# Other order of the last four GEMMs, and the last output quadrant finished in pieces

### What does this kernel compute?

```python
mod = (silu(c) @ wmod).reshape(16, 6, 1, 1024)
sa, ca, ga, sb, cb, gb = (mod[:, i] for i in range(6))
ga, gb = (sign(g) * max(abs(g), 0.25) for g in (ga, gb))     # sign(0) = 1

h = layernorm(x) * (1 + ca) + sa
h = h @ w_in.T + b_in                                         # GEMM 1
y_t = sigmoid(a) * y_(t-1) + b * h_t                          # scan over the tokens
x = x + ga * (y @ w_out.T + b_out)                            # GEMM 2
h = layernorm(x) * (1 + cb) + sb
x = x + gb * tanh(h @ weight @ aux_weight1 @ aux_weight2 + bias)   # GEMM 3
```

### What does the change do?

The list of GEMMs ends in (1,7), (2,7), (3,6), (3,7) instead of (1,7), (3,6), (2,7), (3,7). Chunk 7's x2 goes to XA, since XC still holds chunk 6's x2 when (2,7) writes; after (1,7), instead of after (2,7), the program makes all that the next GEMM needs before it goes on (LATE), and the last LayerNorm is placed in (3,6) as those before are placed in (1,k). In (3,7) the last quadrant is evicted, put through tanh, scaled and added to x2 in four pieces; x2 is read back from the output into XR for this, and each piece goes out with a plain store. In every GEMM that has an early LayerNorm, ScalarE squares the last quadrant after the first of the four CP2 copies and not after all four.

```diff
-for _k in range(1, NCH):
+for _k in range(1, NCH - 1):
     SEQ += [(1, _k), (3, _k - 1), (2, _k)]
-SEQ += [(3, NCH - 1)]
+SEQ += [(1, NCH - 1), (2, NCH - 1), (3, NCH - 2), (3, NCH - 1)]
-LATE = (0, NG - 2)
+LATE = (0, NG - 4)
 def ln_early(n):
-    t, k = SEQ[n]
-    if t == 1 and k >= 1:
-        return 2 * k
+    if n > 1 and SEQ[n - 1][0] == 2:
+        k = SEQ[n - 1][1]
+        return LN_LAST if k == NCH - 1 else 2 * k + 2
     return 1 if n == 1 else None
...
+        def x2_of(k):
+            return XA if k == NCH - 1 else XC
...
+            def xr_last():
+                sy.wait_ge(s_add, NCH)
+                sy.wait_ge(s_sto[RES_Q[3]], 16 * NCH)
+                sy.dma_start(out=XR[:], in_=out_h[NCH - 1, RES_Q[3]]).then_inc(s_xr, 16)
+            def store_last(m):
+                sy.wait_ge(s_fin, m + 1)
+                sy.dma_start(out=out_h[NCH - 1, RES_Q[3], :, m], in_=XA[:, G3_PLACE[3], m]
+                             ).then_inc(s_end, 16)
...
-                        for i in range(4):
+                        for i in range(3 if n == NG - 1 else 4):
                             add_out(n, i)
...
+            def fin_last():
+                ve.wait_ge(s_xr, 16 * (NCH + 1))
+                pl = G3_PLACE[3]
+                for m in range(4):
+                    ve.wait_ge(s_tanh, 3 * NCH - 1 + m + 1)
+                    ve.scalar_tensor_tensor(XA[:, pl, m], XA[:, pl, m], MOD[:, 40 + m, 0:1],
+                                            XR[:, m], ALU.mult, ALU.add).then_inc(s_fin, 1)
...
-                if n == 0:
+                if late:
                     scan(n, 1)
                     scan(n, 2)
                     evict(n, EV11)
                     scan(n, 3)
-                if late and t == 2:
-                    evict(n, EV11)
-                    add(n)
-                    sums(LN_LAST, 1)
-                    sums(LN_LAST, 2)
-                    sums(LN_LAST, 3)
-                    variance(LN_LAST)
-                    rstd(LN_LAST)
-                    for i in range(4):
-                        apply(LN_LAST, i)
...
                 elif le is not None:
-                    copies(n, CP2)
+                    copies(n, CP2, 0, 1)
                     square(le, 3)
+                    copies(n, CP2, 1, 4)
                     hi(n, 3)
...
-            tanh(NG - 1, EV11)
             scale(NG - 1, 2)
-            scale(NG - 1, 3)
+            tanh_last()
```

More of the change, by code:

```diff
@@ L51 @@
 G3_PLACE = [1, 3, 0, 2]
+LN_LAST = 2 * NCH - 1
 def ln_early(n):
-    t, k = SEQ[n]
-    if t == 1 and k >= 1:
-        return 2 * k
+    if n > 1 and SEQ[n - 1][0] == 2:
+        k = SEQ[n - 1][1]
+        return LN_LAST if k == NCH - 1 else 2 * k + 2
     return 1 if n == 1 else None
@@ L72 @@
 MOD_G2 = {(0, 1): 22, (0, 3): 23}
-LN_LAST = 2 * NCH - 1
 def mm_cnt(n, o, m):
@@ L182, in build_program @@
         s_scl = sem("s_scl")
+        s_fin = sem("s_fin")
+        s_end = sem("s_end")
         s_oac = [sem(f"s_oac{i}") for i in range(4)]
@@ L198, in build_program @@
         s_af = sem("s_af")
+        def x2_of(k):
+            return XA if k == NCH - 1 else XC
         def src_of(n):
-            return {1: XA, 2: YB, 3: XC}[SEQ[n][0]]
+            t, k = SEQ[n]
+            return x2_of(k) if t == 3 else (XA, YB)[t - 1]
         def t_src(n, o):
@@ L207, in ln_src @@
         def ln_src(l):
-            return XA if (l == 0 or (l % 2 == 1 and l != LN_LAST)) else XC
+            return XA if of_x(l) else x2_of(chunk_of(l))
         def of_x(l):
-            return ln_src(l) is XA
+            return l == 0 or (l % 2 == 1 and l != LN_LAST)
         def chunk_of(l):
@@ L226, in aff_idx @@
         def aff_idx(l):
-            return 0 if ln_src(l) is XA else 24
+            return 0 if of_x(l) else 24
         def src_ln(n):
@@ L312, in store @@
                 q = RES_Q[i]
-                sy.dma_start(out=out_h[k, q], in_=XC[:, q]).then_inc(s_sto[q], 16)
+                sy.dma_start(out=out_h[k, q], in_=x2_of(k)[:, q]).then_inc(s_sto[q], 16)
             sy.dma_start(out=vecs[:], in_=vec_h).then_inc(s_vec, 16)
@@ L366, in sync_program @@
                     if o == 0 and pt == 2 and n - 1 not in LATE:
-                        store(k - 1, 1)
-                        store(k - 1, 3)
-                        store(k - 1, 2)
+                        kp = SEQ[n - 1][1]
+                        store(kp, 1)
+                        store(kp, 3)
+                        store(kp, 2)
                     if n == 0 and o in (0, 2, 4, 6):
@@ L386, in sync_program @@
                             store(k, 0)
[L387 to L390, removed]
+                    if n == NG - 1 and o == 3:
+                        xr_last()
+            for m in range(4):
+                store_last(m)
             for q in range(4):
                 sy.wait_ge(s_sto[q], 16 * NCH)
-                sy.wait_ge(s_oac[q], 16 * NCH)
+                sy.wait_ge(s_oac[q], 16 * (NCH - (1 if q == G3_PLACE[3] else 0)))
+            sy.wait_ge(s_end, 64)
         def pool_program(gp):
@@ L425, in add_x @@
                     gp.wait_ge(s_ev, ev_cnt(n, (EV22, EV12)[i], 3))
-                gp.dma_start(out=XC[:, RES_Q[i]], in_=x_h[k, RES_Q[i]],
+                gp.dma_start(out=x2_of(k)[:, RES_Q[i]], in_=x_h[k, RES_Q[i]],
                              accum_op=ALU.add).then_inc(s_acc[i], 16)
@@ L432, in add_out @@
                 gp.wait_ge(s_sto[RES_Q[i]], 16 * (k + 1))
-                gp.dma_start(out=out_h[k, RES_Q[i]], in_=XC[:, G3_PLACE[i]],
+                gp.dma_start(out=out_h[k, RES_Q[i]], in_=src_of(n)[:, G3_PLACE[i]],
                              accum_op=ALU.add).then_inc(s_oac[G3_PLACE[i]], 16)
@@ L459, in pool_program @@
                         add_x(n, i)
-                    if k == NCH - 1:
-                        spread(LN_LAST)
         def tensor_program(te):
@@ L556, in tensor_program @@
                                 te.wait_ge(s_row, chunk_of(le) + 1)
-                            if m == 3 and n == NG - 1:
-                                te.wait_ge(s_row, NCH)
                         elif o == 3:
@@ L583, in tensor_program @@
                         mod_step(g)
-                if t == 2 and n in LATE:
-                    te.wait_ge(s_ev, ev_cnt(n, EV11, 3))
-                    stats(LN_LAST, W[3])
         def vector_program(ve):
@@ L669, in evict @@
                 q = RES_Q[i]
-                if t == 2 and k >= 1:
+                if t == 2 and 1 <= k < NCH - 1:
                     ve.wait_ge(s_oac[q], 16 * k)
@@ L675, in evict @@
                     if t == 3:
-                        ve.tensor_tensor(XC[:, G3_PLACE[i], m], ps[m][:], sv[:, m],
+                        ve.tensor_tensor(src_of(n)[:, G3_PLACE[i], m], ps[m][:], sv[:, m],
                                          ALU.add).then_inc(s_ev, 1)
                     else:
-                        dst = YB if t == 1 else XC
+                        dst = YB if t == 1 else x2_of(k)
                         ve.scalar_tensor_tensor(dst[:, q, m], ps[m][:], res_scale(n, i, m)[0],
@@ L706, in add @@
                 ve.wait_ge(s_ev, ev_cnt(n, EV11, 3))
-                ve.tensor_tensor(XC[:, RES_Q[3]], XC[:, RES_Q[3]], XR[:],
+                X = x2_of(k)
+                ve.tensor_tensor(X[:, RES_Q[3]], X[:, RES_Q[3]], XR[:],
                                  ALU.add).then_inc(s_add, 1)
+            def fin_last():
+                ve.wait_ge(s_xr, 16 * (NCH + 1))
+                pl = G3_PLACE[3]
+                for m in range(4):
+                    ve.wait_ge(s_tanh, 3 * NCH - 1 + m + 1)
+                    ve.scalar_tensor_tensor(XA[:, pl, m], XA[:, pl, m], MOD[:, 40 + m, 0:1],
+                                            XR[:, m], ALU.mult, ALU.add).then_inc(s_fin, 1)
             def sums(l, i):
@@ L761, in apply @@
                     ve.wait_ge(s_xq[q], 16 * (chunk_of(l) + 2))
-                if X is XC:
-                    k = NCH - 1 if l == LN_LAST else (l - 2) // 2
-                    ve.wait_ge(s_sto[q], 16 * (k + 1))
+                if not of_x(l):
+                    ve.wait_ge(s_sto[q], 16 * (chunk_of(l) + 1))
                 mark(ve.tensor_tensor(X[:, q], X[:, q],
@@ L930, in vector_program @@
                     apply(le, 3)
+                elif late and le is not None:
+                    apply(le, 2)
+                    apply(le, 3)
                 if n == 0:
@@ L974, in vector_program @@
             evict(NG - 1, EV11)
+            fin_last()
         def scalar_program(sc):
@@ L1071, in c21 @@
                     if t == 3:
-                        a = sc.activation(XC[:, G3_PLACE[2], m], Z[m][:], AF.Tanh,
+                        a = sc.activation(src_of(n)[:, G3_PLACE[2], m], Z[m][:], AF.Tanh,
                                           scale=1.0, bias=bias)
                     else:
-                        a = sc.activation((YB if t == 1 else XC)[:, 2, m], Z[m][:], AF.Identity,
```

(13 more changed lines are left out.)

### What did one profiled run look like?

How to read it: one execution, slowest core, us unless ns; L and a number is a source line. 1 busy time by engine, 2 the same in 40 slices (tenths; PEclk the granted TensorE clock), 3 DMA queues, 4 the chain that set the end, 5 groups by cost and what they waited for, 6 DMA issues and landing times.

```text
span 2213.0 us, 27240 instructions; the slowest of 8 cores (2208.8 to 2213.0 us)
## 1 busy us (share of the span) xinstructions
PE 1975.7 (89%) x9769; PEld 918.4 (42%) x9952; DVE 1521.0 (69%) x1123; ACT 1221.6 (55%) x1423; POOL 94.1 (4%) x140
## 2 busy tenths in 40 slices
PE   6776886499999999999999999999999999999175
PEld 2333443344444444444444444444444444444032
DVE  4424556268976897779777977796779677963651
ACT  4344543255576557655765576557656765554243
POOL 0000000100000000000000000000000000000000
PEclk9888997599999999999999999999999999999588
DMA  9784378356658765876587658665876587348414
GB/s 307 265 276 161 134 266 266 114 165 197 228 163 206 222 230 162 207 219 234 165 212 209 241 160 214 205 244 159 211 212 239 161 206 219 120 133 193 150 57 95
DMA packets 63715, 433.02 MB, mean 196 GB/s; under 512 B 7616, under 2 KB 7872, under 8 KB 14048
## 3 DMA queue, kind: packets, MB, share of 16 engines
q1 hardware_dynamic: 45792, 330.47, 43.9%
q0 software_dynamic: 17792, 100.80, 20.0%
HBM read 341.99 MB, written 89.26 MB: 195 GB/s over the span
## 4 chain that ended last, share of the span: by engine, by line
PE 79%; DMA 8%; DVE 5%; issue 3%; ACT 3%; SPq 0%; POOL 0%; ACTq 0%; DVEq 0%; POOLq 0%
PE z L469 15%; PE z L472 15%; PE z L467 14%; PE w L469 12%; PE w L472 11%; PE w L467 11%; DMA ws_d<-SS 3%; DMA XR<-wmod 3%; DMA SV<-a1t 1%; DMA ws_d<-SQ 1%; PE z L493 1%; DVE SQ L721 1%; ACT SQ L1127 1%; DVE OR L640 1%; PE w L503 0%
## 5 line engine op out<-in xcount | busy, mean ns | idle before, releaser
L469 PE MATMUL z<-OR,WR 128*128 128x512 bf16 x1662 | 636.1, 383 | 61.0 <-DVE OR L640 55.8
L467 PE MATMUL z<-OR,WR 128*128 128x512 bf16 x1592 | 608.4, 382 | 21.5 <-DVE OR L606 21.4
L469 PE MATMUL w<-OR,WR 128*128 128x512 bf16 x1278 | 488.6, 382 | 9.8 <-DVE WR L600 5.6
L467 PE MATMUL w<-OR,WR 128*128 128x512 bf16 x1225 | 467.8, 382 | 8.6 <-ACT MOD L1009 8.5
L472 PE MATMUL z<-OR,WR 128*128 128x512 bf16 x1634 | 425.8, 381 | 1.6
L472 PE MATMUL w<-OR,WR 128*128 128x512 bf16 x1258 | 327.2, 381 | 1.2
L467 PEld LDWEIGHTS z<-OR,WR 128*128 128x128 bf16 x1664 | 164.1, 99 | 279.0 <-issue 87.7
L640 DVE TENSOR_TENSOR OR<-YB,OR 128x2048 bf16<-128x2048 f32 x48 | 109.9, 2290 | 204.4 <-ACT OR L1049 204.4
L469 PEld LDWEIGHTS z<-OR,WR 128*128 128x128 bf16 x1664 | 164.0, 99 | 198.0 <-issue 6.3
L472 PEld LDWEIGHTS z<-OR,WR 128*128 128x128 bf16 x1664 | 163.6, 98 | 198.8 <-issue 4.4
L467 PEld LDWEIGHTS w<-OR,WR 128*128 128x128 bf16 x1280 | 125.9, 98 | 169.4 <-issue 21.9
(11 more groups left out here) (127 smaller groups left out, 2033.1 us busy)
## 6 DMA issues: line engine op xcount, KB each, us to landing
WR<-ws_d SPq DMA_DIRECT2D x168, 1024.0 KB, 6.8
SQ<-xt SPq DMA_DIRECT2D x32, 1024.0 KB, 8.1
XA<-x SPq DMA_DIRECT2D x32, 1024.0 KB, 15.7
out<-XC SPq DMA_DIRECT2D x32, 1024.0 KB, 12.4
out<-XC POOLq DMA_DIRECT2D x32, 1024.0 KB, 14.0
XR<-wmod POOLq DMA_DIRECT2D x48, 512.0 KB, 5.6
XC<-x POOLq DMA_DIRECT2D x24, 1024.0 KB, 11.1
SS<-mr_d POOLq DMA_DIRECT2D x16, 1024.0 KB, 7.3
```

Of the source, the lines that this page charges most:

```text
L467: te.matmul(ps[:], WR[:, wslot, 0, kk, c], OR[:, oslot, 0, kk, :], start=(first and kk == 0), stop=False, skip_group_check=True)
L469: te.matmul(ps[:], WR[:, wslot, 0, kk, c], OR[:, oslot, 1, kk, :], start=False, stop=False, skip_group_check=True)
```

### What were the times without the change?

| | |
|---|---|
| time, median of 3 runs | 2225.36 us (2222.97 to 2588.22) |
| the profiled execution | 2214.5 us; span of its slowest core 2213.0 us |
| spans of the cores, granted clock | 2208.8 to 2213.0 us, 0.950 to 0.953 |
| PE busy | 1975.7 us, 89% of the span |
| DVE busy | 1521.0 us, 69% |
| ACT busy | 1221.6 us, 55% |
| mean HBM traffic | 195 GB/s over the span |
| ACT high half of an operand from YB (L1049), mean | 1897 ns |
| DVE low half of an operand from YB (L640), mean | 2290 ns |
| last four accumulating output stores, issue to landing | 8.2 to 11.2 us, median 8.9 |
| WR loads of 1 MB from 2050 us on, median to landing | 4.8 us |

### What did the forecast say?

TensorE was taken to bound nearly the whole run, though not where the change acts. From 2225.4 us, 38 for the stop and 10 for the tail were subtracted, giving 2177; most likely 2178 us, range 2168 to 2191.

### Faster or slower?

Run time went down by 2.6%.

The kernel after took 2165.33 and 2166.85 us against 2223 to 2225 us before; its ratio to before is 0.9741 (95% interval 0.9712 to 0.9769), 57.6 us less by the ratio, with 51 to 64 by the interval. The median of all its executions, 2190.85 us, isn't used here, since two of the four were disturbed on one die.

A forecast was written before the change was run, and what follows sets the result against it.

The forecast's parts named there:

- The base of the sum: Time of the kernel before from which the forecast subtracted its two savings: 2225.4 us.
- the stop before the last GEMM: Between the last chunk's second GEMM and (3,7): TensorE's 60.2 us idle gives way to 22.2, so 38 us are saved.
- the new stop: Between (1,7) and (2,7): TensorE idle from 1910.2 to 1932.4 us, 22.2 us, while four scans and operand halves are made.
- the half clock after either stop: At TensorE's restart after the old or new gap: half clock costs about the same, so no term in the sum.
- I expect no new stop: In (3,6): the last LayerNorm runs through it without stopping TensorE, VectorE spared a scan, ScalarE given some 6 us more.
- The route to a slower kernel: Before the last GEMM: a late LayerNorm brings back the 60 us gap beside the new one, 2237 us; chance of slower 0.02.
- The tail: After the last matmul: 23.4 us falls to about 13, 10 saved, by finishing the last quadrant in pieces.
- A piece's store: In the tail: the store of one 256 KB piece takes some 3.5 us.
- That store, of the third quadrant: Accumulating store leaving about 4.5 us before the last matmul ends and landing some 5 to 7 us behind it.
- the end of the program: After the last store lands: 6 us to the end of the run.
- the 8.9 that were assumed: Old tail: the accumulating store issued at 2197.95 us lands about 8.9 us later, then some 6 us to the end.
- as it already does: In (3,6): the LayerNorm passes through the GEMM as through a first GEMM of every earlier chunk; no cost was given.

### Why was the prediction off, and where the 57 us came from?

The prediction was 2178 us (2168 to 2191), a gain of 48 us from two terms; the kernel took 2166 us, a gain of 57.6. The direction and the mechanism of both terms were right, and their sizes to within 5 us; the failure is that the sum had no third term, for a wait of 1.76 us that the change takes out of six GEMMs (10.6 us). The base of the sum was 1.6 us high besides (2225.4, where the runs of before at 2223 to 2225 us have a mean of 2223.8).

**The main cause of the gain: the stop before the last GEMM, predicted to give 38 us, gave 33.5.** Before, TensorE stood still for 60.2 us between (2,7) and (3,7), through residual sum, LayerNorm and operands. After, it stands still for 22.3 us between (1,7) and (2,7), through the scans. The prediction had 22.2 for the new stop, summed from VectorE's own row in the trace before: the normalizations left at that point, three scans, the last eviction, the fourth scan, two halves of an operand. With the order changed alone, the time from a common instruction behind the start-up (the statistics matmuls of the LayerNorm in the sixth GEMM, (1,2)) to the end fell from 1453.4 to 1419.9 us, 33.5 less. 1.8 us of the difference to 38 is one more wait of the kind below, which the GEMM (3,6) gets if the square keeps its old place; the statistics of the last LayerNorm, now in TensorE's stream, cost 1.0, and a restart that ran at half clock for 5.1 us where it was 3.3 cost some 0.9. The prediction took the half clock after either stop for equal; on the eight cores of a trace it is 3.0 to 4.0 us before and 2.7 to 5.9 after.

**"I expect no new stop" in (3,6) was right**: with the early LayerNorm of the last chunk in it, and tanh and scaling on ScalarE, the trace after has no wait of TensorE over 0.2 us from (2,7)'s start on. The route to a slower kernel, the old 60 us stop a second time, didn't occur.

**The tail, predicted to fall from 23.4 to 13 us, fell to 12.0, and the figure is partly luck.** With the old end put back into the kernel after, the tail was 23.4 us again and the way from the common instruction to the end 10.2 longer. Inside the 13 two misses cancel. A piece's store was put at 3.5 us, which no row and no run shows; the four landed 6.4 to 7.2 us after their issue, beside an accumulating store of 1 MB. That store, of the third quadrant, was to land 5 to 7 us behind the last matmul and landed 8.3 behind it; the last piece landed 10 behind it. Against that, the end of the program was put at 6 us behind the last landing and took 2 (before 3.8: its last store took 11.2 us to land, not the 8.9 that were assumed). The Trainium skill, page "DMA: Bandwidth & Descriptors", section "Anatomy of one DMA — SWDGE (gpsimd) path", fits a transfer that GpSimd issues by 2.0 us and bytes over 436 GB/s, which gives an estimate of 2.6 us for 256 KB. No run here shows that case: these stores were issued from SyncE's queue and beside another transfer, and took more than twice that, so for them the measurement decides.

**The step that failed: what the diff does in every chunk was taken for nothing.** The prediction said that the LayerNorm goes through (3,6) "as it already does" through the first GEMMs of earlier chunks, and left it at that. In each of those from (1,2) on TensorE waited 1.76 us for the sums of the squared last quadrant, since the square stood in ScalarE's program behind four copies that are paced by TensorE, one per 2.59 us block, and ScalarE idled 1.81 us before each of the last three rather than go on to the square. The diff moves it behind the first copy. With the old place put back into the kernel after, seven such waits (12.3 us) returned, and the way from the common instruction to the end, behind which six of them lie, grew by 10.4 us; with the move alone made in the kernel before, the time fell to 0.9936 of it (0.9913 to 0.9959), and all six waits were gone. Added one after another, the order is worth 33.5 us, the square's place 12.6 and the new end 10.2, which makes the 56.3 us by which this stretch is shorter after; added in the other order, the end is worth 12.4 and the square's place 10.4. Without the square's part the gain was 46 us in the trace, near the 48 that were forecast.

It could have been read before. The page's chain had ScalarE's square and VectorE's sum of squares with 1% of the span each; part of that lies in the stop before (3,7), but where a chain that is 79% TensorE goes over another engine, TensorE can have waited there. The table of who waited for whom names it for the middle of the run: six waits, 10.6 us. The Trainium skill, page "Perfetto Trace Analysis", section "Optimization Strategy", says to look for the gaps of the engine that ought to be saturated and for the semaphore that ends them, and that a gap which recurs can mean too few buffers. The first half is what this needed. The second isn't the cause in this trace: with the buffers unchanged, another place of one instruction in ScalarE's program took all six gaps of 1.76 us away.

**The base of the sum.** The profiled execution before was 2214.5 us and the timed ones 2223 to 2225, and the two profiled spans differ by 49.2 us only, 8 less than the timed runs. Two further executions show that the start-up, up to the statistics matmuls of (1,2), varies (it ended at 759.6 and 761.7 us in the two executions of before, at 766.7 and 775.8 in those of after), while the part behind it took 1453.4 and 1453.0 us before, and 1397.1 and 1396.0 after. So the start-up differs between executions of one kernel, and but for the first of the six waits the change acts behind it. Part of what differs is TensorE's clock: the cores whose statistics of (1,2) came latest, at 766 to 778 us, were granted 0.79 to 0.82 between 200 and 275 us, the others 0.93 to 0.95. It leaves a mark in the mean clock over the whole run, which is on record for the timed runs beside the experiments: in those of before near 2231 us the longest cores have 0.939 to 0.943 and the shorter ones 0.949 to 0.953, as such late and early cores of a trace have (0.939 to 0.941 and 0.949 to 0.950 with the square's move made in the kernel before). So a late start-up explains those. For the timed runs at 2223 to 2225 us beside the kernel after no clock is on record, and for them it stays open.

### What carries over to other kernels?

Cost every hunk of a diff, the unspectacular ones first where they stand in a loop: 1.76 us in each of six GEMMs, 10.6 in all, was worth about as much as the whole rebuilt tail. ScalarE kept to the order of its program here: an instruction that another engine waits for belongs ahead of the copies that are paced by the engine being fed, in the idle time between them. A figure that comes out right, as the tail's did, can be a sum of misses: compare its terms too. Where executions of one kernel differ in their start-up, compare traces from a common instruction behind it, not from zero.

### What did the runs show of the hardware?

- The start-up ended at 759.6 to 777.0 us on the slowest cores of the eight profiled executions, which begin with nearly the same program; the stretch behind it, over 1390 us, repeated within about 1 us for both kernels that were profiled twice.
- In five of the eight executions two to six of the cores were granted 0.79 to 0.82 of TensorE's full clock between 200 and 275 us, against 0.93 to 0.95 on the others; these cores ended the start-up 766 to 778 us into the run, the others 751 to 767. From 580 to 1890 us all 64 cores had 1.00.
- After 60.2 us with only the 2 us of statistics matmuls near 2073 us on TensorE, half clock (1.2 GHz) was granted for about 3.3 us from the restart on; after 22.3 us without a matmul, for about 4.7 us. These are the slowest cores; over the eight cores of each trace it was 3.0 to 4.0 and 2.7 to 5.9 us.
- Plain stores of 256 KB took 6.4 to 7.2 us from issue to landing at the end of the run, beside an accumulating store; loads of 1 MB in the last stages before took 4.8.
